# Expert stages: turning raw rows, a centred gate in four 32-column strips, and stores from SBUF by GpSimd

### What is the reference?

```python
x = x + 0.5 * _L0_ffn_ref(_layernorm(x, axis=-1), L0_ffn_gate_w, L0_ffn_w1, L0_ffn_w2)
x = x + _L0_attn_ref(_layernorm(x, axis=-1), L0_attn_Wq, ...)
x = x + 0.5 * _L0_ffn_ref(_layernorm(x, axis=-1), L0_ffn_gate_w, L0_ffn_w1, L0_ffn_w2)

# _layernorm: (x - m) / jnp.sqrt(v + 1e-05)
# in _L0_ffn_ref:
probs = jax.nn.softmax(xf @ gate_w.T, axis=-1)
scores_sel = _xmoe_route(probs)          # top-p per row, then the best 1024 rows of each expert
h = jax.nn.gelu(jnp.einsum('nd,efd->enf', xf, w1), approximate=False)
y_e = jnp.einsum('enf,edf->end', h, w2)
y = jnp.einsum('ne,end->nd', scores_sel, y_e)
```

### What does the change do?

- Rows are no longer normalised in the front. All raw rows are loaded into one tile of 64 KB a partition (ten loads, pieces of 1 or 2 KB), raw rows are turned, and the gate has its mean taken out of each expert's weights, so that the mean of a row drops out of the logits.
- The gate stands in TensorE as four strips of 32 columns, one for each tile of a group, with 128 moving columns each, in place of 128 columns with 512 moving.
- The reciprocal root is computed for 32 tiles at a time (logarithm and exponential on ScalarE, one Newton step on VectorE) and multiplied into the logits.
- The table holds raw rows, and beside the 8 scores each row's mean and root. In the expert loop VectorE normalises the gathered rows before TensorE turns them, 4 instructions in front of each half of an expert.
- GpSimd stores the rows from SBUF in four pieces once all are loaded, and in the first stage stores them to the output as well, in place of the copy from HBM to HBM.

```diff
-    XB = 6
-    SB = 3
-    EARLY = 6
-    ZW = P - NE
+    LOADS = (1, 1, 1, 1, 2, 2, 2, 2, 2, 2)
+    LOAD_OF = [n for n, size in enumerate(LOADS) for _ in range(size)]
+    STRIP = P // GT
+    BLOCK = STRIP // NE
+    ZW = STRIP - NE
+    STORES = 4
+    SCORED = NE + 2
...
-        src_p = src.rearrange("(p t) d -> p t d", p=P)
+        dst_p = dst.rearrange("(p t) d -> p t d", p=P)
+        src_b = src.rearrange("(p b t g) d -> p b t g d", p=P, b=G // BLOCK, t=GT)
...
+        def tiles_of(g):
+
+            return [g // BLOCK * BLOCK * GT + t * BLOCK + g % BLOCK for t in range(GT)]
...
@@ -253,34 +267,18 @@
             def _(sp):
                 sp.dma_start(gate_in[:, :], gate_w).then_inc(gate_loaded, 16)
 
-                def load(g):
-                    sp.dma_start(xin[g % XB], src_p[:, g * GT:(g + 1) * GT, :]).then_inc(x_loaded[g % XB], 16)
-
-                def store(g):
-                    sp.dma_start(table_p[:, g * GT:(g + 1) * GT, 0:D], xnG[g]).then_inc(rows_stored, 16)
-
-                for g in range(XB):
-                    load(g)
-                for g in range(G):
-                    sp.wait_ge(xn_act, g + 1)
-                    sp.wait_ge(xn_dve, g + 1)
-                    if g + XB < G:
-                        load(g + XB)
-                    if g < EARLY:
-                        store(g)
-                for g in range(EARLY, G):
-                    store(g)
+                for n, size in enumerate(LOADS):
+                    b, at = divmod(LOAD_OF.index(n), BLOCK)
+                    sp.dma_start(xB[:, b, :, at:at + size, :], src_b[:, b, :, at:at + size, :]).then_inc(x_loaded[n], 16)
                 sp.wait_ge(dve_stage, ORDER_READY)
                 for e in range(1, NE, 2):
                     sp.dma_start(key[e * LANES:(e + 1) * LANES, :].rearrange("g (a t) -> g a t", t=T),
                                  order[:, e, :]).then_inc(order_moved, 16)
                 sp.wait_ge(dve_stage, SCORE_READY)
-                sp.dma_start(table_p[:, :, D:D + NE], score[:, :, :]).then_inc(rows_stored, 16)
+                sp.dma_start(table_p[:, :, D:], score[:, :, :]).then_inc(score_stored, 16)
                 for q in range(2):
                     sp.dma_start(w1_in[q][:, :, :], w1_v[q]).then_inc(w_loaded[q], 16)
                     sp.dma_start(w2_in[q][:, :, :], w2_v[q]).then_inc(w_loaded[q], 16)
-                if residual:
-                    sp.dma_start(dst, src).then_inc(rows_stored, 16)
 
                 def move_idx(e):
 
@@ -337,6 +335,14 @@
                                  ).then_inc(consts_ready, 1)
 
 
+                for loaded in x_loaded:
+                    pool.wait_ge(loaded, 16)
+                for n in range(STORES):
+                    pool.dma_start(table_p[:, n * (T // STORES):(n + 1) * (T // STORES), 0:D], xS[n]).then_inc(rows_stored, 16)
+                if residual:
+                    for n in range(STORES):
+                        pool.dma_start(dst_p[:, n * (T // STORES):(n + 1) * (T // STORES), :], xS[n]).then_inc(rows_stored, 16)
+
                 def gather(e):
                     if e >= 2:
                         pool.wait_ge(turned_ps, (e - 1) * 3)
...
@@ -369,50 +376,45 @@
 
             @block.scalar
             def _(act):
+                act.preload_act_table_set("natural_log_exp_and_others")
                 act.wait_ge(turns_ps, 1)
-                act.activation(gateZ[:, :, ZW:ZW + NE], bank[1][:, 0:DK * NE].rearrange("p (k e) -> p k e", k=DK),
+                act.activation(gateZ[:, :, ZW:ZW + NE], bank[2][:, 0:DK * NE].rearrange("p (k e) -> p k e", k=DK),
                                ACT.Copy).then_inc(act_stage, 1)
 
-                def root(g):
-                    act.wait_ge(var_ready, g + 1)
-                    act.activation(std[g % SB][:, :], var[g % SB][:, :], ACT.Sqrt).then_inc(std_ready, 1)
-
-                def normalise(g):
-                    act.wait_ge(rstd_ready, g + 1)
-                    for t in range(DVE_TILES[g], GT):
-                        last = act.activation(xnG[g][:, t, :], xin[g % XB][:, t, :], ACT.Identity,
-                                              bias=shift[g % SB][:, t:t + 1], scale=rstd[g % SB][:, t:t + 1])
-                    last.then_inc(xn_act, 1)
-
                 def turn(g):
-                    act.wait_ge(turns_ps, g + 2 + (g > GV + 1))
+                    act.wait_ge(turns_ps, g + 2 + (g > LATER))
                     if g >= 2:
                         act.wait_ge(logits_ps, g - 1)
-                    act.activation(xnT[g % 2], pair[g % 2][:, :, :], ACT.Copy).then_inc(xnT_ready, 1)
+                    act.activation(xT[g % 2], pair[g % 2][:, :, :], ACT.Copy).then_inc(xT_ready, 1)
+
+                def roots(v):
+                    ts = slice(v * TV, (v + 1) * TV)
+                    act.wait_ge(dve_front, VAR_READY[v])
+                    act.activation(logv[:, ts], var[:, ts], ACT.Ln).then_inc(act_stage, 1)
+                    act.wait_ge(act_stage, ROOTED[v] - 1)
+                    act.activation(root0[:, ts], logv[:, ts], ACT.Exp, scale=-0.5).then_inc(act_stage, 1)
 
                 def copy_logits(v):
                     act.wait_ge(logits_ps, (v + 1) * GV)
-                    act.activation(logitG[:, :], bank[0][:, :], ACT.Copy).then_inc(act_stage, 1)
+                    act.activation(logitT[:, :, :], bank[v][:, 0:2 * P].rearrange("p (c n) -> p c n", c=2),
+                                   ACT.Copy).then_inc(act_stage, 1)
 
                 def exponentials(v):
                     act.wait_ge(dve_stage, SHIFTED[v])
                     act.activation(half_of(prob, v), half_of(work, v), ACT.Exp).then_inc(act_stage, 1)
 
-                root(0)
                 for g in range(G):
-                    if g + 1 < G:
-                        root(g + 1)
-                    normalise(g)
-                    if g >= 1:
-                        turn(g - 1)
-                    if g == GV + 2:
+                    turn(g)
+                    if g == GV:
+                        roots(0)
+                    if g == GV + 1:
                         copy_logits(0)
-                    if g == G - 2:
+                    if g == EXP_AT:
                         exponentials(0)
-                turn(G - 1)
+                roots(1)
                 copy_logits(1)
                 exponentials(1)
-                act.activation(std[1][:, :], var[1][:, :], ACT.Gelu)
+                act.activation(logv[:, 0:GT], var[:, 0:GT], ACT.Gelu)
                 act.wait_ge(dve_stage, ORDER_READY)
...
@@ -453,50 +455,45 @@
             def _(dve):
                 ch = Chain(dve, dve_step)
 
+                dve.wait_ge(gate_loaded, 16)
+                ch(dve.tensor_reduce(gate_sum[:, :], gate_in[:, :], AX.X, ALU.add))
+                ch(dve.tensor_scalar(gate_mean[:, :], gate_sum[:, :], 1.0 / D, None, ALU.mult))
+                dve.tensor_scalar(gate_c[:, :], gate_in[:, :], gate_mean[:, 0:1], None, ALU.subtract).then_inc(dve_front, 1)
+
                 def statistics(g):
-                    q = g % SB
-                    dve.wait_ge(x_loaded[g % XB], g // XB * 16 + 16)
-                    for t in range(GT):
-                        ch.add(dve.bn_stats(stats[q][:, t, :], xin[g % XB][:, t, :]))
+                    dve.wait_ge(x_loaded[LOAD_OF[g]], 16)
+                    for t in tiles_of(g):
+                        ch.add(dve.bn_stats(stats[:, t, :], xn[:, t * D:(t + 1) * D]))
                     ch.wait()
-                    if g >= SB:
-                        dve.wait_ge(xn_act, g - SB + 1)
-                    for t in range(GT):
-                        ch.add(dve.bn_aggr(mv[q][:, t, :], stats[q][:, t, :]))
+                    for t in tiles_of(g):
+                        ch.add(dve.bn_aggr(mv[:, t, :], stats[:, t, :]))
+
+                def variances(v):
+                    ts = slice(v * TV, (v + 1) * TV)
                     ch.wait()
-                    dve.tensor_scalar(var[q][:, :], mv[q][:, :, 1], LN_EPS, None, ALU.add).then_inc(var_ready, 1)
-
-                def scale(g):
-                    q = g % SB
-                    dve.wait_ge(std_ready, g + 1)
-                    ch(dve.reciprocal(rstd[q][:, :], std[q][:, :]))
-                    dve.scalar_tensor_tensor(out=shift[q][:, :], in0=mv[q][:, :, 0], scalar=-1.0, in1=rstd[q][:, :],
-                                             op0=ALU.mult, op1=ALU.mult).then_inc(rstd_ready, 1)
-                    for t in range(DVE_TILES[g]):
-                        last = dve.tensor_scalar(xnG[g][:, t, :], xin[g % XB][:, t, :], mv[q][:, t, 0:1], rstd[q][:, t:t + 1],
-                                                 ALU.subtract, ALU.mult)
-                    last.then_inc(xn_dve, 1)
-
-                for g in range(2):
-                    statistics(g)
-                for g in range(G):
-                    scale(g)
-                    if g + 2 < G:
```

(156 more changed lines are left out.)

13 lines of the change are left out of this document (5 added, 8 removed).

### What did one profiled run look like?

How to read it: one execution, slowest core, us unless ns; L and a number is a source line. 1 busy time by engine, 2 the same in 40 slices (tenths; PEclk the granted TensorE clock), 3 DMA queues, 4 the chain that set the end, 5 groups by cost and what they waited for, 6 DMA issues and landing times. The chain is left out here.

```text
span 2768.9 us, 102913 instructions
## 1 busy us (share of the span) xinstructions
PE 2421.5 (87%) x45278; PEld 1874.3 (68%) x45278; DVE 1628.3 (59%) x3404; ACT 1709.3 (62%) x2183; POOL 931.8 (34%) x1507
## 2 busy tenths in 40 slices
PE   7288655788999999999999999999999999973886
PEld 4255422566787878887787888778788888742554
DVE  7733189788776776666766656767742111177431
ACT  6222134657778787778778777877777777662221
POOL 1178701223222224422222442222243222111787
PEclk9599966899999999999999999999999999985998
DMA  7545411211212112212112221211121111162554
GB/s 243 170 94 104 72 43 31 71 54 56 63 58 63 48 58 64 71 56 67 55 56 66 71 64 59 64 59 58 59 77 58 49 44 50 53 233 55 102 104 72
DMA packets 185103, 207.18 MB, mean 75 GB/s; under 512 B 35984, under 2 KB 151712, under 8 KB 184480
## 3 DMA queue, kind: packets, MB, share of 16 engines
q1 hardware_dynamic: 158880, 165.60, 19.3%
q0 software_dynamic: 24576, 34.10, 7.6%
q10 hardware_dynamic: 1152, 0.26, 0.0%
HBM read 131.68 MB, written 76.02 MB: 75 GB/s over the span
## 5 line engine op out<-in xcount | busy, mean ns | idle before, releaser
L1820 PEld LDWEIGHTS at_mix<-at_val,at_ew 128*64 128x64 f32 x34816 | 1211.4, 137 | 191.5 <-issue 19.0
L1335 ACT ACTIVATE at_ew<-at_ring 128x1024 f32<-128x1024 f32 (+1 forms) x1280 | 1125.3, 898 | 325.7 <-PE at_ring L1802 318.4
L1820 PE MATMUL at_mix<-at_val,at_ew 128*64 128x68 f32 x34816 | 1248.5, 223 | 1.2 <-DVE at_mixed L1624 0.6
L1802 PE MATMUL at_ring<-at_qT,at_kT 98*64 98x512 bf16 (+3 forms) x5120 | 693.4, 351 | 28.5 <-ACT at_ew L1335 19.3
L1256 POOL TENSOR_SCALAR_AFFINE_SELECT at_ew<-at_ew 128x256 f32<-128x256 f32 x512 | 249.8, 490 | 1021.7 <-ACT at_ew L1335 1019.8
L1624 DVE TENSOR_TENSOR at_mixed<-at_mix,at_prob 128x272 f32<-128x272 f32 x256 | 112.3, 439 | 479.9 <-PE at_mix L1820 478.3
L1802 PEld LDWEIGHTS at_ring<-at_qT,at_kT 98*64 98x64 bf16 x5120 | 223.9, 111 | 87.0 <-ACT at_ew L1335 34.9
L1278 POOL TENSOR_TENSOR at_val<-at_vo,at_val 128x256 f32<-128x256 f32 x384 | 274.7, 736 | 7.5
L356 POOL DMA_INDIRECT out_dram<-ffn_xn,ffn_idx_all x128 | 208.4, 1628 | 53.3 <-issue 35.6
L1885 PE MATMUL at_side<-at_w_all,at_turned 128*64 128x512 f32 (+1 forms) x1024 | 203.5, 543 | 20.4 <-ACT at_turned L1351 16.3
L346 POOL DMA_INDIRECT ffn_xn<-table,ffn_idx_all x128 | 125.1, 977 | 270.6 <-DMA ffn_idx_all<-ffn_idx_hi 232.2
(11 more groups left out here) (249 smaller groups left out, 2706.2 us busy)
## 6 DMA issues: line engine op xcount, KB each, us to landing
table<-ffn_xn SPq DMA_DIRECT2D x32, 512.0 KB, 6.6
q_parts<-at_parts SPq DMA_DIRECT2D x64, 192.0 KB, 2.6
k_parts<-at_parts SPq DMA_DIRECT2D x64, 192.0 KB, 2.9
at_qT<-q_parts SPq DMA_DIRECT2D x128, 96.0 KB
at_kT<-k_parts SPq DMA_DIRECT2D x64, 192.0 KB
ffn_front<-in_L_attn_x_dram SPq DMA_DIRECT2D x16, 512.0 KB, 5.7
ffn_w_in<-in_L_ffn_w_dram SPq DMA_DIRECT2D x32, 256.0 KB
at_xin<-out_dram SPq DMA_DIRECT2D x32, 256.0 KB, 6.5
```

The source lines that it names most:

```text
L1335: act.activation(ew[u % NE_BUF][:, a:b], ring[u % 2][:, a:b], ACT.Exp).then_inc(s["exp_ready"], 1)
L1802: lastm = pe.matmul(ring[u % 2][h:h + HALF, at:at + (CH - t) * P], kT[q][:, kc + j * P + h:kc + j * P + h + HALF], qT[q][:, qc + t * P:qc ...
L1820: m = pe.matmul(mix[block_of[u] % 2][h:h + HALF, t * K * VW:(t + 1) * K * VW], ew[u % NE_BUF][:, col + h:col + h + HALF], val[q][:, tile0 ...
```

### What were the times without the change?

| what | value |
|---|---|
| time, median of 3 runs (lowest to highest) | 2763.96 us (2761.33 to 2764.22) |
| span of the profiled execution | 2768.9 us |
| busy over the span: PE, DVE, ACT, POOL | 87%, 59%, 62%, 34% |
| busy in 40 to 60 us (front of the first stage): PE, DVE, ACT, POOL | 19.22, 12.28, 14.00, 0.00 of 20 us |
| busy in 2600 to 2700 us (experts of the last stage): PE, DVE, ACT, POOL | 83.30, 36.67, 21.29, 81.52 of 100 us |
| first gather of the first stage starts | 125.65 us |
| first gather of the last stage starts | 2550.09 us |

### What did the forecast say?

VectorE's statistics were to bound the front and TensorE's chain the end of the expert loop. The earlier order (-26 us) and the normalising (+19 us) summed to -7 us: 2757 us, range 2740 to 2776.

### Did it help?

New time over old: 1.0018, so close to no change.

| | before | after |
|---|---|---|
| time, median of 10 runs each (lowest to highest) | 2762.76 us (2760.22 to 2764.22) | 2767.32 us (2765.06 to 2769.52) |
| span of the profiled execution | 2768.9 us | 2765.5 us |
| routing order complete, first stage | 73.99 us | 56.40 us |
| VectorE's wait for the moved keys, first and last stage | 3.48 and 3.50 us | 26.42 and 9.61 us |
| first gather, first stage | 125.65 us | 130.81 us |

The ratio is 1.0018, with a 95% interval of 1.001 to 1.0026: the change makes the kernel 4.6 us slower.

The account below looks back on a forecast made before the run.

Parts of the forecast that it names:

- the routing order is complete earlier: Front, both stages: order, complete at 74 us, comes 12 to 14 us earlier in each stage, -26 us.
- the keys wait for stores in flight: First stage, moved keys: stores in flight may delay them slightly; no size given.
- the normalising in the expert loop: Expert loop: 4.5 us for the first expert, 4 to 6 us net for the rest, +19 us in two stages.
- strips of columns overlap on TensorE: Gate in the front: column strips overlap, as read from attention's matmuls; gate put at 0.6 to 1 us a group.
- statistics on VectorE would bound the front: Front: VectorE's statistics, about 1.85 us a group, set the pace, and half of the softmax moves under it.
- the estimate of 0.6 to 1 us: Front, TensorE: the gate's time for a group after the change, against 1.88 us before.
- a mean time longer than the step from one matmul to the next: Attention: 34816 matmuls take 36 ns each at a mean of 223 ns, read as strips overlapping.
- TensorE start each expert 2.1 us later: Expert loop: four normalising instructions between slot score and turning of rows delay TensorE about 2.1 us an expert.
- TensorE's chain sets the end: Expert loop: TensorE's chain, nearly balanced with GpSimd's gathers and scatters, sets the end, so GpSimd hides only part of 2.1 us.
- GpSimd waited 2.45 us for the last expert's result: Expert loop, kernel before: this 2.45 us wait was taken as the sign that TensorE's chain sets the end.
- the 4.5 of the forecast: Expert loop, first expert: its rows wait for VectorE's start, some 4.5 us.
- strongest way to a slower kernel: Expert loop: seven experts pay 2.1 us fully beside the first's 4.5, +36 against -26, 2774 us; slower overall: chance 0.32.

### Why was the prediction wrong?

The forecast was 2757 us, 6 us or so faster; the kernel came out at 2767.32, 4.6 us slower than before. The main cause is the 8.4 MB of the first stage's output, which GpSimd now stores ahead of the moved keys: with that one store held back until the keys have landed, and nothing else changed, the kernel took 2749.47 us, 17.9 us less, and with the old copy in its place 2748.39 us. Both are faster than before.

That the time still lies within the forecast's range of 2740 to 2776 us is luck: the missing 29.0 us for the keys were partly cancelled by the front's gain and the expert loop's loss, which came out 8.8 and 11.1 us better than forecast.

The terms of the sum, with both stages together:

| term | forecast | measured |
|---|---|---|
| the routing order is complete earlier | -26 us | -34.8 us (17.6 and 17.2) |
| the keys wait for stores in flight | "slightly", no number | +29.0 us (26.42 - 3.48 and 9.61 - 3.50) |
| the normalising in the expert loop | +19 us | +7.9 us in the loops' profiles; the time without it is 10.6 us less |
| sum of these rows | -7 us | +2.1 us by the profiles, +4.6 us timed |

The loops' 7.9 us are against the changed kernel without the normalising; the difference of the two sums, 2.5 us, is not settled: the attention, which was not changed, differed by more than that from profile to profile.

**The front: right in kind, too small.** The forecast read that strips of columns overlap on TensorE, and that statistics on VectorE would bound the front. The gate's 16 matmuls of 128 columns take 0.65 us of a group, where 4 of 512 columns, as many columns in all, took 1.88: the strips do run side by side, at the good end of the estimate of 0.6 to 1 us. The forecast had read this from a mean time longer than the step from one matmul to the next, which is no sign of strips by itself: the full-width turns of rows have a mean of 303 ns too, and 8 of them take 1.09 us. Statistics set the pace, with 1.70 us a group (TensorE needs 1.60), not the estimated 1.85, which over 16 groups is 2.4 us. The order came 17 us earlier in each stage, where 12 to 14 were forecast; where the rest came from is not settled. The Trainium skill, "TensorEngine Tiling (Array Packing)", section "When to Use Tiling", has four-fold column tiling for a stationary of 32 columns; the trace agrees in that the gate's time fell from 1.88 to 0.65 us for the same columns.

**The keys: the step that failed.** The forecast said that the stores in flight may delay the moved keys slightly, in the first stage, and put no number on it; it measured +22.9 us there and +6.1 in the last stage. This was the largest unpriced term, and it turned the forecast gain into a loss. The rows to price it were there: before, the copy of the output and the scores were issued behind the keys, and the writes ran at 339 GB/s. 16.8 MB at that rate take 50 us. From the last load, which came at 27.5 us after the change, they end at 77 us, and the order was forecast at about 61: the collision was to be seen, 16 us of it. What decided was that a small move does not slip past a large store: VectorE could go on at 83.79 us, when the stores had just ended (the DMA moved 426 GB/s from 68 to 80 us and 36 from 84 to 88). The Trainium skill, "DMA: Bandwidth & Descriptors", section "Queues, rings and completion order", says that a transfer's semaphore increment lands only after every earlier write of that DMA engine, across its queues. The waits agree: 26.42 us with 16.8 MB issued ahead of the keys, 9.75 with 8.4 and 3.41 with none, though the keys are issued on queues of their own; no run here shows the single packets, so whether that rule or the sharing of the DMA engines holds the keys stays open.

Nor does it help to move everything behind the keys. With all stores held back until then the keys' wait was 3.41 us, but the first gather waited until 135.59 us for the last store, and the kernel took 2766.35 us. The table has to be written before the gather, the output need only be there before the first scatter, and the keys are on the path between: the table goes ahead of the keys, the output behind.

**The width of the table's row: not seen at all.** The change adds two words to a row, so that its pitch grows from 1056 to 1064 bytes, and the forecast gave this no price. Stores into the table fell from 339 GB/s to 240. With the kernel before and a row of 1064 bytes, where SyncE still issues the stores, they ran at 243 GB/s, a store of 512 KB took 10.2 us to land in place of 6.9 and the scores 20.2 us in place of 7.8; with the changed kernel and a row of 1088 bytes the stores ran at 330 GB/s and the time was 2755.45 us, 11.9 us less. This makes the keys' wait longer, in the last stage by nearly all that it grew: there it fell from 9.61 us to 3.39, in the first from 26.42 to 21.76. The better row and the later output together were not tried.

**The expert loop: mis-sized by a factor of about two.** The forecast had TensorE start each expert 2.1 us later and held that TensorE's chain sets the end, because GpSimd waited 2.45 us for the last expert's result. The mechanism was read rightly, TensorE waits for VectorE's normalising, but for 0.8 to 1.1 us in the later experts, half of the 2.1; for the first expert's rows it waits 4.68 us, close to the 4.5 of the forecast. But the chain was not TensorE's. Of TensorE's waits between 2560 and 2765 us, first in the kernel before with a wide table (the same expert loop as before), then after the change (us in total, times, longest):

```profile
PE ffn_pair L803 <- DMA ffn_xn<-table,ffn_idx_all: 12.7, 4, 5.8
```

```profile
PE ffn_pair L820 <- DVE ffn_xn L681: 11.4, 8, 4.7
```

TensorE had 12.7 us of waiting for gathered rows, that is, for GpSimd; after the change it waits 11.4 us for VectorE instead. GpSimd sets the pace. Its waits for VectorE's results from 2545 to 2769 us bear this out, first in the profile of before, then in the kernel before with a wide table:

```profile
POOL out_dram L356 <- DVE ffn_xn L670: 7.6, 5, 3.3
```

```profile
POOL out_dram L357 <- DVE ffn_xn L671: 2.1, 7, 0.3
```

In the second GpSimd never waits more than 0.3 us for a result.

What remains of the normalising is chiefly the first expert: the first scatter came 24.2 and 23.5 us after the first gather, and 21.2 and 21.3 with the normalising left out, which is a price of 3.0 and 2.3 us where 4.5 were forecast. The other seven experts cost 1.4 and 1.2 us, where 4 to 6 were forecast. Even the first expert's price seems to come from the order of VectorE's work more than from the normalising itself. After the change its rows waited in the last stage until VectorE had prepared the later experts' lists of slots, at 2559.3 us. With all stores held back until the keys had landed, VectorE was done with them at 2550.4 us and then waited 3.84 us for the rows, and the loops took 205.0 and 205.5 us with the normalising, against 204.8 without it.

The forecast's strongest way to a slower kernel, every expert paying the 2.1 us in full, did not happen. By its own terms it was +38.4 us (seven times 2.1 and 4.5, in two stages), not +36.

The reading that TensorE's chain sets the end rested on one execution. In the profile of before, TensorE's 64 small matmuls of a list of slots came in pieces with gaps for which the trace names no releaser:

```profile
2627.68 1.21 PE L774 MATMUL ffn_bank<-ffn_front 128*32 128x64 bf16 x31
2629.40 0.22 PE L774 MATMUL ffn_bank<-ffn_front 128*32 128x64 bf16 x2 [0.52 <-issue]
2630.13 0.25 PE L774 MATMUL ffn_bank<-ffn_front 128*32 128x64 bf16 x3 [0.51 <-issue]
2630.88 0.31 PE L774 MATMUL ffn_bank<-ffn_front 128*32 128x64 bf16 x5 [0.49 <-issue]
...
2633.77 0.85 PE L774 MATMUL ffn_bank<-ffn_front 128*32 128x64 bf16 x13 [0.33 <-issue]
```

The kernel with the wide table runs the same code in one piece in its profile:

```profile
2619.92 2.06 PE L775 MATMUL ffn_bank<-ffn_front 128*32 128x64 bf16 x64
```

From the first gather to the last scatter the first of the two took 211.8 and 210.2 us in its two stages, the second 204.8 and 205.1. The profiled span of before (2768.9) is itself 4.7 us longer than the longest of its ten timed runs (2764.22) and 6.1 longer than their median, so part of these 12 us was probably not in its usual runs. How much is not shown, as there is one profile of that kernel; the 2.45 us of waiting that the forecast leaned on are not there in the other profile of the same loop.

### What carries over to other kernels?

When a change moves bulk stores, ask what small transfer on the path will be issued while they are in flight, and price it by the bytes ahead of it: 16.8 MB ahead of eight moves of 32 KB cost 22.9 us here, and the same bytes, half ahead of the keys and half behind them, 6.3. Give each bulk transfer the place between its source and its first reader where nothing small waits for it; behind the keys the output's store held up neither the search nor the first gather. Check the pitch of a row in HBM whenever fields are added to it, and look at a second execution before reading a balance between two engines from waits of 2 us.

### What did the runs show of the hardware that was not expected?

- Two words more in a table row slowed every write into it. Stores of 1 KB pieces ran at 339 GB/s at a pitch of 1056 bytes, at 240 at 1064 and at 330 at 1088; the scores, 8192 pieces, took 7.8 us to land as 32 bytes at 1056, 20.2 as 40 bytes at 1064 (both with the old front) and 7.9 as 64 bytes at 1088 (last stage). For the 1 KB pieces it is not the issuing engine: SyncE's ran at 243 GB/s and GpSimd's at 240, both at 1064. Which property of the pitch decides, and whether the piece matters for the scores, was not tried.
- The scores' small pieces occupy the DMA engines while they move next to nothing: in this window of the profile after, under the search, the DMA share (the column before the last; it adds up the times of packets and can pass 1) is 1.97 at 19 GB/s.

```profile
88.00:92.00 4.00, 0.49 (x4) 0.33 (x4) 3.44 (x18) 1.99 (x5) 0.00 (x0) 0.50 1.97 19
```

- After the change TensorE's first product of most experts ran in part at the lower clock. In the expert shown the first half of an expert's first product took 5.23 us, where the one of before took 3.67, and the granted clock of the stretch from 2612 to 2617 us was 0.67, so part of it ran at 1.2 GHz; before, the stretch from 2611 to 2616 us had 1.00, all at 2.4 GHz. TensorE had waited 1.00 us for VectorE, and after turning the rows it was idle for 1.16 us more:

```profile
2609.90 1.09 PE L820 MATMUL ffn_pair<-ffn_ident,ffn_xn 128*128 128x128 f32 x8 [1.00 <-DVE ffn_xn L681]
2612.16 5.23 PE L831 MATMUL ffn_bank<-ffn_xn,ffn_w1T 128*128 128x512 f32 x8 [1.16 <-issue]
```

  The wait alone does not bring this: with all stores held back until the keys had landed, TensorE waited 1.04 us for VectorE in the last stage and was idle for 1.16 more, and the same product took 3.67 us at a granted clock of 1.00 (2584 to 2588 us). What decides is open. It cost the loop little, as GpSimd sets the pace: from the first scatter to the last that stage took 184.6 us with fewer such slow products, and the same stage 184.8 us after the change.

- The gaps in TensorE's run of small matmuls, 6.9 us in place of 2.06 for the same 64, came in the one profile of the kernel before and in no profile of the other kernels; what makes them is open.
